# Other engines for the first norm's roots and the silu in an adaLN attention and mixture-of-experts block

## The diff under test

The vector c (the first 4 columns of `early`) gets its own transfer on ScalarE's queue; the rest of `early` stays on SyncE's. After its exponential the silu's add, power of -1 and product are Pool instructions, no longer VectorE ones. For batches 0 and 1, VectorE no longer adds eps and Pool no longer raises to -0.5: ScalarE takes the root of variance + eps, and VectorE its reciprocal, ahead of the tiles. Batch 0's second piece of q is copied after the first softmax row. The last filler product has 64 columns in place of 128.

```diff
+        ones = sb("ones", [P, B])
+        minus_ones = sb("minus_ones", [P, B])
+        eps = sb("eps", [P, 1])
+        std = sb("std", [P, 2, T])
...
@@ SyncE
-            sp.dma_start(early_sb[:], early).then_inc(early_in, 16)
+            sp.dma_start(early_sb[:, B:], early[:, B:]).then_inc(early_in, 16)
@@ Pool
             pool.memset(wst[:], 0.0).then_inc(filler_ready, 1)
+            pool.memset(ones[:], 1.0)
+            pool.memset(minus_ones[:], -1.0)
+            pool.memset(eps[:], EPS).then_inc(eps_ready, 1)
...
+            pool.wait_ge(c_in, 16)
+            pool.wait_ge(silu_exp_ready, 1)
+            pool.tensor_tensor(silu_d[:], silu_e[:], ones[:], ALU.add).then_inc(silu_steps, 1)
+            pool.wait_ge(silu_steps, 1)
+            pool.tensor_tensor(silu_r[:], silu_d[:], minus_ones[:], ALU.pow).then_inc(silu_steps, 1)
+            pool.wait_ge(silu_steps, 2)
+            pool.tensor_tensor(silu_s[:], silu_r[:], c_t, ALU.mult).then_inc(silu_steps, 1)
             def rsqrt_var(n, b, ves, rss):
-                pool.wait_ge(ves, b + 1)
+                pool.wait_ge(ves, b - 1 if n == 0 else b + 1)
...
-                if b < 2:
-                    return
                 normalise(0, b, x_sb, (), 0, n_sb[:, b], n_ready)
...
-            norm1(0)
-            norm1(1)
@@ ScalarE
-            act.wait_ge(early_in, 16)
+            act.dma_start(early_sb[:, 0:B], early[:, 0:B]).then_inc(c_in, 16)
+            act.wait_ge(c_in, 16)
             act.activation(silu_e[:], c_t, ACT.Exp, scale=-1.0).then_inc(silu_exp_ready, 1)
...
+            def std_make(b):
+                act.wait_ge(eps_ready, 1)
+                act.wait_ge(mean_var1_ready, b + 1)
+                act.activation(std[:, b], mv[:, 0, b, :, 1], ACT.Sqrt, bias=eps[:, 0:1]).then_inc(std_ready, 1)
-            def q_split_hi(b):
+            def q_split_hi(b, pieces=None):
...
                 for n, (ps, cs) in enumerate(q_pieces(b)):
+                    if pieces is not None and n not in pieces:
+                        continue
...
+            std_make(0)
             ht_make(0)
-            q_split_hi(0)
+            q_split_hi(0, (0,))
+            std_make(1)
...
                     if u == 0 and i == 1:
+                        q_split_hi(0, (1,))
                         ht_make(1)
@@ VectorE
                 i.then_inc(mvs, 1)
+                if n == 0 and b < 2:
+                    return
...
             def norm1(b, t0, t1):
+                if t0 == 0:
+                    dve.wait_ge(std_ready, b + 1)
+                    dve.reciprocal(rstd[:, 0, b], std[:, b]).then_inc(rstd1_ready, 1)
                 dve.wait_ge(rstd1_ready, b + 1)
...
             stats1(0)
-            dve.wait_ge(silu_exp_ready, 1)
-            dve.tensor_scalar(silu_d[:], silu_e[:], 1.0, None, ALU.add).then_inc(silu_steps, 1)
-            dve.wait_ge(silu_steps, 1)
-            dve.reciprocal(silu_r[:], silu_d[:]).then_inc(silu_steps, 1)
-            dve.wait_ge(silu_steps, 2)
-            dve.tensor_tensor(silu_s[:], silu_r[:], c_t, ALU.mult).then_inc(silu_steps, 1)
             norm1(0, 0, HT)
@@ TensorE
             filler(4, HT * P)
-            filler(1, P)
+            filler(1, P // HB)
+            pe.wait_ge(early_in, 16)
             pe.wait_ge(silu_steps, 3)
             modulation(t_ps[0], (SA, CA, GA))
```

More of the change, by code:

```diff
@@ L193, in adaln_attention_moe @@
         early_in = sem("early_in")
+        c_in = sem("c_in")
+        eps_ready = sem("eps_ready")
+        std_ready = sem("std_ready")
         x_in = [sem(f"x_in{b}") for b in range(B)]
```

## The program it belongs to

```python
mod = (_silu(c) @ wmod).reshape(4, 6, 1, -1)
sa, ca, ga, sb, cb, gb = (mod[:, i] for i in range(6))
ga = (2 * (ga >= 0) - 1) * jnp.maximum(jnp.abs(ga), 0.25)      # gb likewise
h = _layernorm(x) * (1 + ca) + sa                              # (x - mean) / sqrt(var + eps)
x = x + ga * attention(h, Wq, Wk, Wv)
h = _layernorm(x) * (1 + cb) + sb
x = x + gb * moe(h)       # one shared expert and 8 routed ones, the top 2 weighed in, gelu
```

## Where the time went without the edit

| what | value |
| --- | --- |
| time, median of 3 (lowest to highest) | 171.92 us (170.78 to 173.01) |
| the profiled execution: its time / its span | 170.76 us / 168.8 us |
| TensorE (PE) busy in the span | 161.7 us, 96% |
| VectorE (DVE) busy | 141.5 us, 84% |
| ScalarE (ACT) busy | 132.5 us, 78% |
| Pool (POOL) busy | 47.7 us, 28% |
| chain that ended last: PE, DVE, DMA, POOL | 88%, 7%, 2%, 1% |

### One profiled run, no edit

The page is one execution under the profiler, slowest core; times in us unless marked ns, Lnnn a source line. Parts: engine busy times, 40 slices in busy tenths (PEclk is TensorE's granted clock), DMA queues, the critical chain, the costliest instruction groups (busy, mean ns, idle before and its releaser), DMA issues.

```text
span 168.8 us, 3023 instructions
## 1 busy us (share of the span) xinstructions
PE 161.7 (96%) x836; PEld 130.7 (77%) x836; DVE 141.5 (84%) x397; ACT 132.5 (78%) x245; POOL 47.7 (28%) x57
## 2 busy tenths in 40 slices
PE   7969999999999989999999999999999999999992
PEld 5637688989999868888878877888888888888860
DVE  1886877967995999997789998899999898989842
ACT  3338768879679999998598689979879889878842
POOL 3245580587968230000392000093000000000000
PEclk9999999999999999999999999999999999999999
DMA  5990000000000491000581010077010078010001
GB/s 184 390 382 2 4 0 0 0 6 0 0 0 0 137 295 75 0 0 8 185 278 39 0 62 0 8 248 249 2 62 2 8 228 268 1 64 4 0 0 62
DMA packets 6752, 13.72 MB, mean 81 GB/s; under 512 B 920, under 2 KB 1328, under 8 KB 6480
## 3 DMA queue, kind: packets, MB, share of 16 engines
q1 hardware_dynamic: 6736, 13.54, 23.5%
HBM read 12.42 MB, written 1.11 MB: 80 GB/s over the span
## 4 chain that ended last, share of the span: by engine, by line
PE 88%; DVE 7%; DMA 2%; issue 1%; POOL 1%; ACT 0%; DVEq 0%
PE bank L937 21%; PE bank L939 20%; PE bank L938 20%; PE bank L1029 7%; PE bank L1003 4%; PE bank L992 4%; PE bank L1015 2%; PE bank L1056 2%; DMA x_sb<-x 2%; DVE n_sb L611 1%; PE bank L969 1%; PE bank L954 1%; PE bank L1067 1%; DVE stats L591 1%; PE bank L1167 1%
## 5 line engine op out<-in xcount | busy, mean ns | idle before, releaser
L547 ACT ACTIVATE p_sb<-bank,late_sb 128x512 f32<-128x512 f32 x72 | 49.1, 683 | 5.7 <-PE bank L939 4.5
L559 ACT ACTIVATE t_hi<-pt_sb 128x512 fp32r<-128x512 f32 x64 | 40.3, 630 | 7.0 <-DVE pt_sb L874 6.1
L882 DVE TENSOR_TENSOR t_lo<-pt_sb,t_hi 128x512 fp32r<-128x512 f32 x64 | 43.7, 683 | 1.5 <-ACT t_hi L559 1.3
L937 PE MATMUL bank<-t_hi,w_hi 128*128 128x512 f32 x72 | 29.4, 408 | 0.9 <-DVE t_lo L882 0.8
L937 PE MATMUL bank<-h_hi,w_hi 128*128 128x512 f32 x72 | 28.9, 402 | 0.0
L939 PE MATMUL bank<-h_hi,w_lo 128*128 128x512 f32 x72 | 28.5, 396 | 0.0
L938 PE MATMUL bank<-t_lo,w_hi 128*128 128x512 f32 x72 | 28.5, 395 | 0.0
L938 PE MATMUL bank<-h_lo,w_hi 128*128 128x512 f32 x72 | 28.5, 395 | 0.0
L939 PE MATMUL bank<-t_hi,w_lo 128*128 128x512 f32 x72 | 28.4, 395 | 0.0
L392 POOL TENSOR_TENSOR ex<-euler,le 128x32 f32<-128x32 f32 x2 | 12.5, 6252 | 40.6 <-DVE le L683 40.6
L874 DVE TENSOR_TENSOR pt_sb<-p_sb,wb_even 128x512 f32<-128x512 f32 x32 | 21.8, 682 | 1.8 <-ACT p_sb L547 1.8
(11 more groups left out here) (132 smaller groups left out, 247.3 us busy)
## 6 DMA issues: line engine op xcount, KB each, us to landing
wb_even<-wt_dram SPq DMA_DIRECT2D x16, 256.0 KB, 4.9
w_sb<-wt_dram SPq DMA_DIRECT2D x16, 256.0 KB, 4.7
w_sb<-w SPq DMA_DIRECT2D x2, 1152.0 KB, 8.0
x_sb<-x SPq DMA_DIRECT2D x4, 256.0 KB, 4.3
out<-x_sb SPq DMA_DIRECT2D x3, 256.0 KB, 2.0
early_sb<-early SPq DMA_DIRECT2D x1, 386.0 KB, 3.2
out<-x_sb SPq DMA_DIRECT2D x2, 128.0 KB, 1.7
late_sb<-late SPq DMA_DIRECT2D x1, 205.5 KB, 4.0
```

Of the source, the lines that this page charges most:

```text
L547: act.activation(act_sb[:, K % SL], hid_ps[K % AHEAD][:], ACT.Gelu, bias=b1[:, k // HC, k % HC:k % HC + 1]).then_inc(gelu_ready, 1)
L559: act.activation(t_hi[:, K % SL], src[:, K % SL], ACT.Copy).then_inc(t_hi_ready, 1)
L882: dve.tensor_tensor(t_lo[:, K % SL], src[:, K % SL], full(t_hi[:, K % SL]), ALU.subtract).then_inc(t_lo_ready, 1)
L937: pe.matmul(ps, lhs[0], rhs[0], start=start, stop=False)
```

## Timing with the edit

Run time went up by 0.77%.

| | before | after |
| --- | --- | --- |
| median of 20 runs each (lowest to highest) | 171.66 us (170.67 to 173.46) | 172.71 us (172.24 to 174.13) |
| ratio after / before, 95% interval | | 1.0077 [1.0055, 1.0099] |
| profiled execution: time / span | 170.76 / 168.8 us | 172.24 / 170.4 us |
| first row maximum starts | 10.20 us | 11.73 us |
| batch 1's transposes start | 12.36 us | 13.81 us |

The kernel is 0.8% slower: a small loss, but its interval is clear of 1. The profiled execution of before is among the fastest of its kernel, so the two spans differ by more (1.6 us) than the medians (1.05 us).

What follows compares the result with a forecast made beforehand. Only the first 12 us, a chain through the first normalisation, were touched; TensorE bounds nearly all the rest. 0.25 us gained less 0.2 given back, net 0 to 0.3 of 171.92, gave 171.8 us, range 170.7 to 172.8.

Steps and rivals of the forecast that it cites:

- net 0 to 0.3 us gained: Whole kernel: 0.25 us gained at the first row maximum, 0.2 us given back, of 171.92 us; no measurable difference.
- Both should be hidden: ScalarE's two added table loads, 1.28 us each, fit behind batch 0's exponential and in idle time before the first softmax row.
- 0.6 us earlier: Batch 0's first normalised tiles: ready some 0.6 us earlier, with root and reciprocal replacing Pool's power of 1.04 us.
- sized near 0.16 us each: Batch 0's square root and reciprocal on the chain: each near the 0.16 us of a small step.
- The silu has slack on Pool, and the filler decides when modulation starts.: Ahead of modulation: c lands earlier, so the silu has slack even with a 1.04 us Pool power; the filler decides.
- 64 filler columns are worth 0.23 us.: TensorE's filler before modulation: 1,152 columns took 4.21 us, so 64 fewer end about 0.23 us earlier.
- A lead of 0.25 us at the first row maximum.: Early chain up to the first row maximum: about 0.25 us gained, not 0.6, because the filler decides.
- 0.2 us given back by batch 1's reciprocal.: Right ahead of batch 1's tiles at 10.89 us, on the chain: reciprocal with hand-over adds about 0.2 us.
- Behind batch 1's transposes the kernel is TensorE's, so only their start counts.: From 12.36 us to the end TensorE bounds nearly throughout; the change is worth what it moves those transposes.
- The strongest way to a loss: loads that don't fit and a late silu, 175.5 us.: Early chain grows by up to two loads and a power, 3.6 us, to about 175.5 us; slower by over 2% 0.02.

## Review

### Why the prediction was wrong

It forecast 171.8 us and no measurable difference, net 0 to 0.3 us gained. The kernel took 172.71 us against 171.66, ratio 1.0077 [1.0055, 1.0099]: inside the range given, but a loss clear of the measurement, where no difference was forecast. Two steps failed: that the table loads are hidden, and that the silu has slack behind the filler; and the clock that fell after the second was put at nothing.

**The main cause.** TensorE was idle for 0.98 us ahead of the modulation products, its granted clock fell to 0.50 from about 7.5 to 10.9 us, and q and the first scores ran at that clock: the four q products took 1.98 us on the chain against 1.33. With a longer filler alone, and everything else of the change in place, the gap was closed, the clock stayed at 1.00, q took 1.34 us, and the kernel took 171.38 us (0.9984 [0.9952, 1.0016] of before). Over all executions the filler went with the clock: in three kernels with the silu on Pool and a short filler (the change, the change with its last filler product put back at 128 columns, the change with swapped waits) 30 of 44 had a mean granted clock of 0.990 or less, in the two with the longer filler 4 of 24. The Trainium skill, on the page "TensorE: Matmul & The Clock Gate", section "What's actually happening", has the array's clock gated by how busy TensorE has recently been, to 1.2 or 2.4 GHz; the trace agrees, with 1.00 and 0.50 and nothing lasting between them.

That the gap costs the time is shown by closing it. That the clock carries the cost is shown in the profiled executions, and less surely in the others: four executions with the gap (one of the change, three with only the last filler product put back) had a mean granted clock of 1.000 and were no faster, at 172.27 to 172.42 us. In the kernel before, of 15 executions with such a mean, six took 170.67 to 171.05 us and nine 171.60 to 172.21.

**The second cause.** The Sqrt table load of 1.28 us stood on the chain, between the variance, which ScalarE had by 4.86 us, and the root at 6.18 us. With only the two waits ahead of the root swapped, so that the load ran from 4.01 us, the kernel took 172.12 us (1.0026 [0.9990, 1.0061]), an interval that just overlaps that of the change. The swap shows more clearly beside the longer filler, with the clock up: batch 1's transposes then started at 12.24 us in place of 12.83, and the kernel took 170.88 us (0.9926 [0.9894, 0.9958]). By the ratios the two edits give 0.9% and 0.5%, together 1.5%: about the sum. The lowest times say the same: 172.24 us for the change, 1.08 less with the longer filler, 0.46 less with the swapped waits, 1.61 less with both, which is 170.63 us against 170.67 before. So the mended change equals the kernel before at its best.

Point by point:

- *"Both should be hidden", the table loads; the first between the exponential and batch 0's root.* This failed. There was room (exponential done at 3.89 us, variance at 4.80), but the load carried the variance's wait and started at 4.88. So the first tiles were ready later than with Pool's power, 6.72 against 6.09 us, not 0.6 us earlier. The root and the reciprocal, sized near 0.16 us each, took 0.31 and 0.19 us on the chain. The second load, ahead of the first softmax row, was hidden, as said: it ended at 11.67, the row maximum at 12.42 us.
- *The silu has slack on Pool, and the filler decides when modulation starts.* This failed and opened the gap. Here c landed at about 3.66 us and the silu was done at 5.63: three Pool steps of 0.20, 1.03 and 0.20 us with 0.08 us between them. That is 0.21 us later than on VectorE before (5.42 us), although its exponential began 0.75 us earlier: from exponential to silu Pool took 1.74 us where VectorE had taken 0.78. The filler had ended at 4.79.
- *64 filler columns are worth 0.23 us.* Mis-sized: putting them back alone shortened the idle time by 0.17 us. The larger miss is the pace of the rest: the same filler products that ended at 5.44 us in the profiled execution of before ended at 4.94 there, so the filler of the change ended at 4.79 and not near 5.21 us.
- *A lead of 0.25 us at the first row maximum.* It became a lag of 1.53 us: 0.63 of it ahead of batch 0's last two transposes, nearly all from the load, and 0.90 from the clock.
- *0.2 us given back by batch 1's reciprocal.* Its place was right and its size too large: 0.10 us on the chain, and the four tiles behind it took 1.13 us in place of 1.33. From row maximum to transposes the change takes 1.39 us (12.42 to 13.81) and before took 1.47 (10.89 to 12.36).
- *Behind batch 1's transposes the kernel is TensorE's, so only their start counts.* This held: they start 1.45 us later, and the span is 1.6 us longer.
- *The strongest way to a loss: loads that don't fit and a late silu, 175.5 us.* Both its conditions came true in part, but at a price of about 0.6 us for the load, since it replaced a power of 1.04 us; the clock, which cost more, was not in it.

The ScalarE page of the Trainium skill ("ScalarE: Activation LUTs", section "What ACT_TABLE_LOAD costs") gives a switch of tables as 1283 ns and a drain of 1380 ns. The trace agrees on the load (1.28 us) and shows no such drain here: the root started 0.02 us behind it, and with the waits swapped the load started 0.01 us behind the exponential.

What stays open: why the clock falls in some runs of a kernel and not in others (it fell in the kernel before too: ten of 35 executions had a mean of 0.985 to 0.988), and whether the silu back on VectorE, with c's own transfer kept, would have closed the gap, which wasn't tried.

### What to carry to other kernels

A table load is placed in front of its activation and can inherit one of its waits: where two waits stand there, see in the trace which one the load starts on, and put the early one where the load takes it. When a change moves what TensorE waits for, or shortens its filler, ask what TensorE does in the meantime: here a gap of 0.98 us was followed by half the clock in the dense stretch that came after. Filler has to reach to the slowest of what TensorE waits for, not to the time at which the old kernel happened to be ready.

### What the runs showed of the hardware

- The idle time comes first and the fall much later: idle from 4.79 to 5.77 us, granted clock 0.50 only from about 7.5 us, back at 1.00 by 11.0 us. TensorE was busy for 1.36 of the 1.5 us from 7.5 to 9.0 us, at half the clock. With the longer filler and the swapped waits TensorE was idle for 0.36 us before 5.70 us, and the granted clock stayed at 1.00 up to 14 us.
- In the first microseconds the granted clock of the rows doesn't explain how long matmuls take: at 1.00 throughout, the same filler products took 4.21 us in the profiled execution of before (1.23 to 5.44 us) and 3.71 us (1.23 to 4.94 us) in that with only the last filler product put back. The six modulation products behind it took 1.03 and 0.80 us. So a recorded 1.00 doesn't prove full pace there.
- A small power on Pool (128 x 4) takes 1.03 us, its sum and product 0.20 us each, against 0.16 to 0.18 us for each of the three steps on VectorE.
